# First expert phase and attention in one block, attention's weights loaded onto the dead W1 tile

## What was changed

The first expert phase and attention share one block, with one clearing of semaphores after both. The end of f0 (loads of the results, gates, adds to X) moves into attention's code. SyncE issues attention's weights once W1 has been split (`w1l_done`), behind the stores of the kept weights, and they land on the memory of W1, which is dead by then; other tiles are reordered in memory so that they lie on dead tiles too. The maxima of the weights, the high parts and the all-reduce come in front of the adds; the scale chain stands behind the first half's adds and in front of the second half's. The layer norm and the latent are done half by half.

```diff
@@ attention, SyncE @@
+            sp.wait_ge(ffn["w1l_done"], E)
             sp.dma_start(wd[:, :], w["w_kv_down"]).then_inc(w_in, 16)
 ...
             sp.dma_start(wo.rearrange("p (h d) -> p h d", d=D), w["w_out"].rearrange("(h p) d -> p h d", p=P)).then_inc(w_in, 16)
+            for buf in range(XB):
+                sp.wait_ge(ffn["y_stored"][buf], 16 * len(range(buf, NS, XB)))
+            for half in range(2):
+                for k in range(K):
+                    src = y_rows[k * TOK:(k + 1) * TOK, :].rearrange("(t p) d -> p t d", p=P)
+                    sp.dma_start(Yk[k][:, halves[half], :], src[:, halves[half], :]).then_inc(yk_loaded[half][k], 16)
@@ attention, GpSimd @@
+            pool.wait_ge(wh_done, 2)
+            pool.tensor_tensor(wd_l[:, :], wd[:, :], wd_h[:, :].bitcast(FP32), ALU.subtract).then_inc(wl_done, 1)
+            pool.tensor_tensor(wv_l[:, :], wv, wv_h[:, :].bitcast(FP32), ALU.subtract).then_inc(wl_done, 1)
+            pool.wait_ge(wmax_done, 1)
+            pool.partition_all_reduce(wmax_all[:, :], wmax[:, :], P, bass.bass_isa.ReduceOp.max).then_inc(wmax_red, 1)
+            pool.wait_ge(gates_done, 1)
+            pool.wait_ge(yk_loaded[1][1], 16)
+            pool.tensor_tensor(Yk[1][:, halves[1], :], Yk[1][:, halves[1], :],
+                               gate[:, 1, halves[1]].unsqueeze(2).to_broadcast([P, HALF, D]), ALU.mult).then_inc(share[1], 1)
+            for part, whole in enumerate((wq, wk)):
+                pool.wait_ge(wh_done, 3 + part)
+                pool.tensor_tensor(wqk_l[:, part, :], whole[:, :], wqk_h[:, part, :].bitcast(FP32), ALU.subtract).then_inc(wl_done, 1)
             pool.memset(V[:, :].rearrange("p (x v) -> p x v", v=VC)[:, :, VC - 1:VC], 1.0).then_inc(ones_done, 1)
@@ attention, ScalarE @@
+            act.wait_ge(ffn["gap_done"], 1)
+            act.activation(ex[:, :], gden[:, :], ACT.Exp).then_inc(ex_done, 1)
             act.wait_ge(w_in, 80)
+            act.wait_ge(ffn["kept_stored"], 16 * (2 + 3 * E))
             act.activation(wd_h[:, :], wd[:, :], ACT.Copy).then_inc(wh_done, 1)
             act.activation(wv_h[:, :], wv, ACT.Copy).then_inc(wh_done, 1)
             for part, whole in enumerate((wq, wk)):
                 act.activation(wqk_h[:, part, :], whole[:, :], ACT.Copy).then_inc(wh_done, 1)
+            act.activation(warm[:, :], c["eps"][:, 0:1], ACT.Sqrt)
+            act.wait_ge(gates_done, 1)
+            act.wait_ge(yk_loaded[1][0], 16)
+            for t in range(HALF, NT):
+                last = act.activation(Yk[0][:, t, :], Yk[0][:, t, :], ACT.Copy, scale=gate[:, 0, t:t + 1])
+            last.then_inc(share[0], 1)
 ...
+            deviation(0)
+            normal(0)
+            high_xnT(0)
+            high_xnT(1)
+            deviation(1)
+            normal(1)
+            high_latT(0)
+            high_latT(1)
+            high_xnT(2)
+            high_xnT(3)
+            high_latT(2)
+            high_latT(3)
@@ attention, TensorE @@
+            turn_xn(0)
+            pe.wait_ge(wl_done, 2)
+            latent(0)
+            latent(1)
+            turn_xn(1)
+            latent(2)
+            latent(3)
             pe.wait_ge(lat_done, 4)
@@ attention, VectorE @@
+            dve.wait_ge(ex_done, 1)
+            link(dve.tensor_scalar(gden[:, :], ex[:, :], 1.0, 2.0, ALU.add, ALU.mult))
 ...
             dve.wait_ge(w_in, 80)
             link(dve.tensor_reduce(wmax[:, 0:1], wd[:, :], AX.X, ALU.max, apply_absolute_value=True))
 ...
+            for k in range(K):
+                dve.wait_ge(yk_loaded[0][k], 16)
+                for t in range(HALF):
+                    last = dve.scalar_tensor_tensor(out=X[:, t, :], in0=Yk[k][:, t, :], scalar=gate[:, k, t:t + 1],
+                                                    in1=X[:, t, :], op0=ALU.mult, op1=ALU.add)
+                link(last)
+            measure(0)
             dve.wait_ge(wmax_red, 1)
 ... (the 13 operations of the scale chain)
+            dve.wait_ge(scale_done, 2)
+
+            ts = halves[1]
+            dve.wait_ge(share[0], 1)
+            link(dve.tensor_tensor(X[:, ts, :], X[:, ts, :], Yk[0][:, ts, :], ALU.add))
+            dve.wait_ge(share[1], 1)
+            link(dve.tensor_tensor(X[:, ts, :], X[:, ts, :], Yk[1][:, ts, :], ALU.add))
+            normal(0)
+            measure(1)
+            low_of(dve, xnT_l, xnT_h, 0, xnT_high, xnT_done)
+            low_of(dve, xnT_l, xnT_h, 1, xnT_high, xnT_done)
+            normal(1)
+            low_of(dve, latT_l, latT_h, 0, lat_high, lat_done)
+            low_of(dve, latT_l, latT_h, 1, lat_high, lat_done)
+            low_of(dve, xnT_l, xnT_h, 2, xnT_high, xnT_done)
+            low_of(dve, xnT_l, xnT_h, 3, xnT_high, xnT_done)
+            low_of(dve, latT_l, latT_h, 2, lat_high, lat_done)
+            low_of(dve, latT_l, latT_h, 3, lat_high, lat_done)
@@ program @@
         with nc.cleanup_on_exit():
-            ffn_phase(nc, "f0", c, w, X, scratch, x_in=x, x_out=out if phases == "f" else None)
-        if "a" in phases:
-            with nc.cleanup_on_exit():
-                attention_phase(nc, c, dict(w_kv_down=w_kv_down, w_kv_up=w_kv_up, w_q=w_q, w_out=w_out), X)
 ...
+            with nc.Block() as block:
+                ffn = ffn_phase(nc, "f0", c, w, X, gates, scratch, block, x_in=x)
+                attention_phase(nc, c, dict(w_kv_down=w_kv_down, w_kv_up=w_kv_up, w_q=w_q, w_out=w_out), X, gates, wd,
+                                scratch["y"], block, ffn)
+        with nc.Block() as block:
+            ffn_phase(nc, "f1", c, w, X, gates, scratch, block, x_out=out)
```

More of the change, by code:

```diff
@@ L91, with ffn_phase @@
 CONSTANTS_MADE = 29
-def ffn_phase(nc, tag, c, w, X, scratch, x_in=None, x_out=None):
+def ffn_phase(nc, tag, c, w, X, gates, scratch, block, x_in=None, x_out=None):
     FP16 = mybir.dt.float16
@@ L109, in sem @@
             return nc.alloc_semaphore(name=f"{tag}_{name}")
+        gate, gden, ex = gates
+        if prepares:
+            W1 = sb("W1", [P, E * F])
         W1h = sb("W1h", [P, E * F], FP16)
         W1l = sb("W1l", [P, E * F], FP16)
+        W2 = sb("W2", [P, E * FC, D])
         w1un = sb("w1un", [P, 1])
-        W2 = sb("W2", [P, E * FC, D])
         wrc = sb("wrc", [P, E])
         br = sb("br", [P, E])
-        post = sb("post", [P, 3, E * D])
         stats = sb("stats", [P, NT, 6])
@@ L198, in ffn_phase @@
             w1scale = sb("w1scale", [P, 1])
+        else:
+            Yk = sb("Yk", [P, K, NT, D])
+        post = sb("post", [P, 3, E * D])
+        gat_u = sb("gat_u", [P, NS + XB], U32)
+        sca_u = sb("sca_u", [P, NS + XB], U32)
+        eid = sb("eid", [1, NS + XB], I32)
+        stat2 = sb("stat2", [P, 2, 6])
+        mvp = sb("mvp", [P, XB, 2, 2])
+        sdp = sb("sdp", [P, XB, 2])
+        rsp = sb("rsp", [P, XB, 2])
+        z = sb("z", [P, 2, D])
+        y = sb("y", [P, XB, D])
+        yg = sb("yg", [P, 2, D])
+        yo = sb("yo", [P, XB, D])
         banks = [ctx.enter_context(nc.psum_tensor(f"{tag}_bank{i}", [P, 512], FP32)) for i in range(8)]
@@ L284, in ffn_phase @@
         y_rows = scratch["y"]
-        block = ctx.enter_context(nc.Block())
         HALF = NT // 2
@@ L364, in _ @@
                     keep_piece(n)
[L366 to L373, removed]
-            if x_out is not None:
+            if x_out is not None:
+                for buf in range(XB):
+                    sp.wait_ge(y_stored[buf], 16 * len(range(buf, NS, XB)))
+                for half in range(2):
+                    for k in range(K):
+                        src = y_rows[k * TOK:(k + 1) * TOK, :].rearrange("(t p) d -> p t d", p=P)
+                        sp.dma_start(Yk[:, k, halves[half], :], src[:, halves[half], :]).then_inc(yk_loaded[half][k], 16)
                 dst = x_out.rearrange("b (t p) d -> p (b t) d", p=P)
@@ L421, in _ @@
                     gather(i + LEAD)
[L423 to L428, removed]
+            if x_out is not None:
+                pool.wait_ge(gates_done, 1)
+                ts = slice(HALF, NT)
+                pool.wait_ge(yk_loaded[1][1], 16)
+                pool.tensor_tensor(Yk[:, 1, ts, :], Yk[:, 1, ts, :],
+                                   gate[:, 1, ts].unsqueeze(2).to_broadcast([P, HALF, D]),
+                                   ALU.mult).then_inc(share[1], 1)
         @block.scalar
@@ L474, in _ @@
                 act.wait_ge(w1_loaded, 16)
-                act.activation(Yk[:, :, :, :].rearrange("p k t d -> p (k t d)"), W1[:, :], ACT.Square, scale=math.sqrt(2.0) / W1MAX,
+                act.activation(lo1h[:, :, :].rearrange("p t d -> p (t d)"), W1[:, :], ACT.Square, scale=math.sqrt(2.0) / W1MAX,
                                accum_out=squares[:, 0:1]).then_inc(squares_done, 1)
@@ L556, in _ @@
                 step(i, i % XB)
[L558 to L564, removed]
+            if x_out is not None:
+                act.wait_ge(gap_done, 1)
```

(207 more changed lines are left out.)

19 lines of the change are left out of this document (2 added, 17 removed).

## The computation

```python
def _L0_attn_ref(x, w_kv_down, w_kv_up, w_q, w_out):     # 16 heads of 64, latent rank 128
    latent_kv = x @ w_kv_down
    k, v = split(latent_kv @ w_kv_up)
    q = x @ w_q
    att = softmax(causal(q @ k.T * HEAD_SIZE ** -0.5))
    return (att @ v) @ w_out

def _L0_ffn_ref(x, Wr, br, W1, b1, g1, be1, W2, b2, g2, be2):   # 8 experts, top 2, F = 512
    probs, idx = top_k(softmax(x @ Wr + br), 2); probs = probs / probs.sum()
    h = layernorm(relu(x @ W1[e] + b1[e]), g1[e], be1[e])
    y = layernorm(relu(h @ W2[e] + b2[e]), g2[e], be2[e])
    return sum over the two experts of probs * y

x = x + 0.5 * ffn(layernorm(x))
x = x + attn(layernorm(x))
x = x + 0.5 * ffn(layernorm(x))
```

## Baseline

| | us |
|---|---|
| time before, median of 3 (861.29 to 861.75) | 861.62 |
| the profiled execution, its own time | 862.51 |
| span of that profile | 860.8 |
| PE busy | 696.7 (81%) |
| ACT busy | 648.3 (75%) |
| DVE busy | 639.6 (74%) |
| POOL busy | 570.1 (66%) |

### Its profile

One profiled execution on the slowest core, in us unless ns is written; L12 is line 12 of the kernel. 1 busy time (PEld: TensorE's weight loads), 2 busy tenths in 40 slices (PEclk: granted clock), 3 DMA queues, 4 the chain that ended last, 5 costly groups with the idle time before them and its releaser, 6 DMA issues. The chain is left out here.

```text
span 860.8 us, 25008 instructions
## 1 busy us (share of the span) xinstructions
PE 696.7 (81%) x7181; PEld 487.2 (57%) x7181; DVE 639.6 (74%) x1947; ACT 648.3 (75%) x1251; POOL 570.1 (66%) x625
## 2 busy tenths in 40 slices
PE   4959999302889999999999999999998651999960
PEld 4437777202645666666666666666665450777740
DVE  5867788555887888778888788887887177587773
ACT  6367777424669999999999999999999640777761
POOL 3164777423208988988889888898889702477751
PEclk8769999756899999999999999999999855999995
DMA  7331334143303343343433434334342172111115
GB/s 252 97 80 36 105 112 126 49 124 92 85 1 75 87 99 75 85 99 84 101 70 85 105 84 98 69 84 110 80 91 50 31 239 97 36 51 54 50 37 154
DMA packets 91169, 76.17 MB, mean 88 GB/s; under 512 B 43491, under 2 KB 71331, under 8 KB 90726
## 3 DMA queue, kind: packets, MB, share of 16 engines
q1 hardware_dynamic: 86118, 65.21, 29.7%
q0 software_dynamic: 4992, 10.23, 4.8%
HBM read 24.65 MB, written 12.46 MB: 43 GB/s over the span
## 5 line engine op out<-in xcount | busy, mean ns | idle before, releaser
L1242 POOL TENSOR_TENSOR at_Pl<-at_Pf,at_Ph 128x512 f16<-128x512 f32 x288 | 331.9, 1159 | 49.4 <-ACT at_Ph L1323 46.0
L1316 ACT ACTIVATE at_Pf<-at_bank,lnscale,at_unscale 128x512 f32<-128x512 f32 x288 | 223.2, 775 | 16.4 <-PE at_bank L1479 4.4
L1323 ACT ACTIVATE at_Ph<-at_Pf 128x512 f16<-128x512 f32 x288 | 179.4, 623 | 0.0
L1667 DVE CUSTOM_DVE_ANT_0 at_mx_masked<-at_bank,maskrow 128x128 bf16<-128x128 f32 (+3 forms) x256 | 124.9, 489 | 44.4 <-PE at_bank L1457 40.4
L403 POOL DMA_INDIRECT f_xg<-x_rows,f_gat_u x78 | 83.0, 1064 | 94.3 <-DVE f_gat_u L828 71.0
L1494 PE MATMUL at_bank<-at_V,at_Ph 128*128 (+1 forms) x1152 | 140.7, 194 | 3.2 <-POOL at_Pl L1242 3.2
L1496 PE MATMUL at_bank<-at_V,at_Ph 128*128 (+1 forms) x1152 | 137.6, 194 | 0.0
L1498 PE MATMUL at_bank<-at_V,at_Pl 128*128 (+1 forms) x1152 | 136.9, 195 | 0.0
L1471 PE MATMUL at_bank<-at_QQ,at_KK 128*128 128x512 f16 (+3 forms) x384 | 126.4, 329 | 8.2 <-ACT at_Pf L1316 7.6
L1494 PEld LDWEIGHTS at_bank<-at_V,at_Ph 128*128 128x128 f16 x1152 | 109.0, 98 | 25.6 <-issue 6.5
L1475 PE MATMUL at_bank<-at_QM,at_KM 128*128 128x512 f16 (+3 forms) x384 | 122.1, 327 | 1.1 <-DVE at_QM L1701 1.1
(11 more groups left out here) (271 smaller groups left out, 1565.5 us busy)
## 6 DMA issues: line engine op xcount, KB each, us to landing
at_KK<-at_KH SPq DMA_DIRECT2D x64, 128.0 KB, 2.4
f_Yk<-y_rows SPq DMA_DIRECT2D x8, 512.0 KB, 6.2
at_QQ<-at_QH SPq DMA_DIRECT2D x32, 128.0 KB, 2.3
at_QQ<-at_QL SPq DMA_DIRECT2D x32, 128.0 KB, 2.4
at_QM<-at_QH SPq DMA_DIRECT2D x32, 128.0 KB, 2.3
at_KM<-at_KL SPq DMA_DIRECT2D x32, 128.0 KB, 2.4
f_W<-in_L_ffn_W_dram SPq DMA_DIRECT2D x1, 2048.0 KB, 9.8
x_rows<-f_xhl SPq DMA_DIRECT2D x4, 512.0 KB, 6.3
```

What stands on the lines that cost most here:

```text
L1242: pool.tensor_tensor(Pl[:, (NC * s + t) % RP, :], Pf[:, t % RF, :], Ph[:, (NC * s + t) % RP, :], ALU.subtract).then_inc(pl_done, 1)
L1316: act.activation(Pf[:, t % RF, :], ps_st[(s + t) % RS][:, :], ACT.Exp, bias=c["lnscale"][:, 0:1], scale=unscale[:, 0:1]).then_inc(exp_done, 1)
L1323: act.activation(Ph[:, (NC * s + t) % RP, :], Pf[:, t % RF, :], ACT.Copy).then_inc(ph_done, 1)
L1667: dve.tensor_tensor_reduce(out=mx_masked[:, t % 2, 0:cols], in0=ps_mx[t % 2][:, 0:cols], in1=c["maskrow"][:, 512 - cols:512], scale=1.0, s ...
```

## A guess before measuring

The prediction took a serial stretch between the last expert matmuls and the first projection, not an engine, as the bound: 861.6 us less 16.9 saved there plus 1.5 at the boundary after attention gives 846 us, range 842 to 852.

## Timing with the edit

Faster: a run takes 0.53% less time than it did.

The changed kernel took 858.9 us (median of 12), against 863.2 us for the kernel before in the same comparisons (median of 12; 861.6 in the three runs above). The ratio is 0.9947, 95% interval 0.9927 to 0.9967: faster by half a per cent, about 4.6 us. The forecast was 846 us. The profiled execution has a span of 856.2 us against 860.8.

The account below looks back on a forecast made before the run.

Parts of the forecast that it names:

- save 16.9 us in front of the first projection: Between first expert phase and attention: the first projection starts at about 200.7 us instead of 217.57, 16.9 us earlier.
- 184.3 was forecast: Start of GpSimd's product for the second half: all-reduce ends at 177.4 us, then 6.94 idle; product ends at 186.2.
- The sum: Times added from the gates (166.2 us) to the first projection (about 200.7), then 861.6 - 16.9 + 1.5 for the kernel.
- The last add 1.2: VectorE's last add to X, behind GpSimd's product: takes 1.2 us and ends at 187.5.
- first normalisation 1.8, second statistics 2.3: VectorE's layer norm by halves behind the last add: 1.8 us, then 2.3 us, on the way to the first projection.
- 5.9 us from the last maximum to the end of GpSimd's all-reduce: Behind the five weight maxima, which end at 171.5 us: the all-reduce is done 5.9 us later, at 177.4.
- the scale chain fits in front of the product: VectorE's small scale operations, behind the all-reduce: claimed to fit in front of GpSimd's product for the second half.
- the forecast had 13.2 us: Last add's end (187.5) to first projection (about 200.7): normalisations, statistics, low parts, transposes, split, latent product and its split.
- The splits and maxima: Weight preparation before attention: done while the results are in flight, with gates at 166.2 and five maxima of 5.3 us.
- 1.5 us for a possible longer clearing of semaphores: Boundary after attention: up to 4 us of the removed boundary's cost might return there; 1.5 us was added back.
- The forecast's main way to be wrong: Steady loops of attention: moved tiles and early weight loads slow them; 4% costs 18 us, giving 864 us; slower 0.04.

Follow-up runs that it names:

- the three variants: Edits of the changed kernel: GpSimd held back while VectorE normalises (853.0 us); all-reduce behind the product (851.0 us); that plus low parts before the product (850.9 us).

## Afterwards

### Why the prediction was wrong: GpSimd held up VectorE twice

**The main cause.** The change was forecast to save 16.9 us in front of the first projection, out of 861.6 in all, and saved 5.4 there; the kernel came out 0.5% faster (858.9 us) where 846 were forecast. What was missing is 11.4 us, and GpSimd accounts for all of it: the two parts below add up to 11.7, and the rest of the way was 0.3 shorter than forecast. 8.5 us is VectorE blocked by GpSimd's elementwise work and memsets: the last add to X took 3.28 us instead of 1.23, a scale operation on 8 columns 1.95 instead of 0.17, and five normalising operations 6.07 instead of 1.37. 3.2 us is GpSimd's product for the second half (its scaling of one share of the results with the gates, which the last add to X waits for) starting at 187.5 us where 184.3 was forecast. With GpSimd's later work merely held back until VectorE had normalised, the three durations fell to 1.23, 0.17 and 1.37 us and the kernel took 853.0 us, ratio 0.9881 to the kernel before (interval 0.9853 to 0.9910), against 0.9947 for the change (0.9927 to 0.9967).

**The step that failed.** The sum gave the last add and VectorE's operations behind it the lengths they had in the kernel before ("The last add 1.2", "first normalisation 1.8, second statistics 2.3"). There GpSimd had nothing to do beside the last add and the normalisations: its memsets ran beside the statistics, and its low parts beside maxima and operations that read PSUM. The change put GpSimd's product first and the low parts, the memsets and the scaling of wo right behind it, and it was the product that released VectorE, so both engines started together. I worked out when GpSimd's queue would be free and did not lay it beside VectorE's. The trace of the kernel before already held the warning, in the add in front of the last one:

```profile
178.90 1.90 POOL L426 TENSOR_TENSOR f_Yk<-f_Yk,f_gate 128x1024 f32<-128x1024 f32 x1 [11.29 <-DMA f_Yk<-y_rows]
...
179.64 2.23 DVE L932 TENSOR_TENSOR X<-X,f_Yk 128x1024 f32<-128x1024 f32 x1 [1.90 <-ACT f_Yk L563]
...
193.23 0.17 DVE L1777 SCALAR_TENSOR_TENSOR at_negmean<-at_mv,at_rstd 128x8 f32<-128x8 f32 x1
193.31 1.37 DVE L1780 TENSOR_SCALAR at_xn<-X,at_mv,at_rstd 128x128 f32<-128x128 f32 x5
```

Beside GpSimd's product, which ended at 180.80 us, that add took 2.23 us; the equal add right behind it, with GpSimd idle, took 1.23.

The Trainium skill, SBUF — State Buffer, section "SBUF: two separate sides", has the rule: VectorE and GpSimd share one pair of ports, and it is an exclusive lock. Whichever starts first holds it for its whole instruction, if VectorE's operation is in a two-port mode, or has two SBUF inputs while GpSimd's reads SBUF. By that rule, the traces agree: the slowed operations have two SBUF inputs or are fp32 tensor-scalar operations from SBUF to SBUF, and the scale operation of 1.95 us ended at 194.98, when GpSimd's subtraction did (194.95). Statistics over X beside GpSimd's scaling of wo stayed at 1.63 us, and a two-input operation beside memsets alone took its usual 0.17 us. Which mode the tensor-scalar operations ran in no trace shows.

**The place of the all-reduce was priced almost right and judged wrongly.** The forecast counted 5.9 us from the last maximum to the end of GpSimd's all-reduce (5.53 idle, 0.39 of work) and 6.94 idle behind it, so 186.2 for the end of the product; it was 189.4. The idle time in front was 8.2 us (171.53 to 179.69), the time behind 7.4. The results were being transferred during the 8.2 us; with the all-reduce moved behind the product, where none are, it was 5.7 us. That fits the transfers as the cause, which was not varied by itself. More important, I took this cost as given and wrote that the scale chain fits in front of the product. It fits only because the all-reduce makes the product late. With the all-reduce moved behind the product and the chain behind the second normalisation, the product started 12.2 us after the last scatter instead of 20.7, and the kernel took 851.0 us, ratio 0.9840. So 8.5 us of the product's time was the price of the order, of which the forecast had seen about 5.4 (184.3 against 178.9).

**The rest of the way to the first projection was sized well.** From the end of the last add to the first projection the forecast had 13.2 us (187.5 to 200.7; its terms as written add up to 12.9). The changed kernel took 19.4, and 12.9 without the 6.5 us of blocking in that stretch. The splits and maxima ran while the results were in flight, as forecast, to 171.5 us. With the all-reduce behind the product and the low parts in front of it, the projection came 33.9 us after the last scatter, against 34.1 in the forecast, but that match is luck: there the product began 5.3 us sooner after the last scatter than forecast, and what that gave was lost again, about 1.5 us in the first half's adds beside the low parts, 1.3 in the second normalisation beside memsets, and 2.4 in the scale chain, now on VectorE's path.

**The expert phase in front.** The sum left the first expert phase as it was. In the four kernels with the new placement (the change and the three variants) its first gather started 1.1 to 2.1 us later than in the kernel before (40.57 us). In each, TensorE had waited for a small transfer of b1's parts, and started behind it later by the same amount (23.1 to 24.2 us against 22.02). Why that transfer came later was not tried. The last scatter came at 166.79 us in the changed kernel against 166.64, so nothing is seen of it there; but that profile also had the higher granted clock from 42 to 110 us (0.94 against 0.90). In the three variants (0.91, 0.86, 0.91) the last scatter came 1.3, 4.2 and 1.0 us later than in the kernel before. What the new placement and the weight loads (from 141.26 us on) cost the expert phase as a whole is therefore open, with one profile of each kernel; the later gather alone is 1.1 to 2.1 us.

**The boundary after attention.** I added 1.5 us for a possible longer clearing of semaphores; it grew by 0.9 us (1.30 to 2.21), and the same 2.2 us stood in all four kernels with the joined block. A further 1.2 us was lost between the first maxima and the end of attention, and 0.9 to 1.3 us in each of the three variants. Its cause was not tried. The forecast's main way to be wrong, that the steady loop would lose 4%, did not come about: this stretch, which holds the loop, lost 0.25%.

### What to carry over

When two engines that can block each other, as VectorE and GpSimd did here, get their work from the same event, lay their timelines side by side, not each by itself, and keep the free engine's work away from the moment in which the other is on the critical path: two waits in GpSimd's list gained some 6 us here (ratio 0.9881 for 0.9947). GpSimd's all-reduce cost 5.5 us or more of idle time in front and 6.7 or more behind, so what another engine waits for goes in front of it. A duration read from a trace holds for the neighbours that it had in that trace; if the same operation stands there twice with different lengths, as the two adds did (2.23 and 1.23 us), look at what ran beside each.

### What the runs showed of the hardware

- GpSimd's idle time around the all-reduce. In front of it: 5.53, 5.67 and 5.85 us where no large transfer ran; 9.15 and 8.46 us beside the four result transfers (8.2 and 7.5 of it after the last maximum, which it waits for). Behind it, up to the next elementwise operation: 6.94, 7.41, 6.85 and 6.66 us. A memset directly behind the all-reduce started at once (188.10 us against 187.83), and the 6.83 us came only in front of the first tensor-scalar operation after the memsets. The Trainium skill, GPSIMD Engine Reference, section "Instruction dispatch", gives about 6 us for the first call of freshly loaded code. By that rule, the traces agree for the times in front without transfers; that code is loaded they do not show. Behind the all-reduce they show a like price once more.
- The length of a collision depends on the other's instruction, not on one's own: an operation on 8 columns (0.17 us alone) took 1.95 us beside a GpSimd subtraction, and the five normalising operations, 0.34 us each alone, had a median of 1.93 us beside that subtraction and the memsets. GpSimd lost too: the second low part took 3.31 us instead of 2.36.
